# Layer-norm sums of one stage from a fused update and from ScalarE's squares, in place of VectorE's statistics

### Which function is being tuned?

```python
def _layernorm(x, axis=-1, eps=1e-05):
    m = jnp.mean(x, axis=axis, keepdims=True)
    v = jnp.var(x, axis=axis, keepdims=True)
    return (x - m) / jnp.sqrt(v + eps)
...
    x = x + 0.5 * ffn0(_layernorm(x))
    x = x + s4_0(_layernorm(x))
    x = x + 0.5 * ffn0(_layernorm(x))
    x = x + 0.5 * ffn1(_layernorm(x))
    x = x + s4_1(_layernorm(x))
    x = x + 0.5 * ffn1(_layernorm(x))
```

### What does the change do?

For items 23 to 38, whose statistics VectorE took during the conv steps, the mean and the variance are made otherwise. The update that writes the rows such an item reads (updates 7 to 22) becomes a fused operation that also leaves each row's sum. GpSimd multiplies the sum by -1/512, in the step of item n+7. ScalarE squares rows minus mean and accumulates the row sum of squares, in the step of item n+6, right after it normalises item n+5; the squares themselves go into the slot of `normalised` that is overwritten later. GpSimd scales that sum by 1/512, adds epsilon, takes the power and multiplies by minus the mean. VectorE's two operations per item, `bn_stats` and `bn_aggr`, are left out for these sixteen. For the other items GpSimd's two first operations change places.

```diff
+MEAN_AHEAD, SQUARE_AHEAD = 7, 6
...
+SUMMED = range(TILES + STATS_AHEAD, 2 * TILES + STATS_AHEAD)
+assert all(ITEMS[n].x_from[0] == "light" for n in SUMMED)
+FEEDS_SUMMED = {ITEMS[n].x_from[1] - 1: n for n in SUMMED}
...
         def stats_step(dve, n):
+            if n in SUMMED:
+                return
             wait_rows(dve, n)
...
         def aggregate_step(dve, n):
-            dve.wait_ge(stats_raw, n + 1)
+            if n in SUMMED:
+                return
+            dve.wait_ge(stats_raw, counted(n) + 1)
             nc.vector.bn_aggr(mv[:, n % LN_SLOTS, :], bnst[:, n % LN_SLOTS, :]).then_inc(stats_ready, 1)
+
+        def mean_step(pool, n):
+            slot = n % LN_SLOTS
+            pool.wait_ge(light_updated, ITEMS[n].x_from[1])
+            pool.wait_ge(norm_done, n - LN_SLOTS + 1)
+            nc.gpsimd.tensor_tensor(minus_mean[:, slot, :], row_sum[:, ITEMS[n].tile, :], consts[:, 5:6], ALU.mult
+                                    ).then_inc(mean_made, 1)
+
+        def square_step(act, n):
+
+            slot = n % LN_SLOTS
+            act.wait_ge(transposed, n - LN_SLOTS + 1)
+            act.wait_ge(mean_made, summed(n) + 1)
+            nc.scalar.activation(LN[:, slot, :], x_tile(ITEMS[n].tile), ACT.Square, bias=minus_mean[:, slot, :],
+                                 accum_out=square_sum[:, slot, :]).then_inc(squares_summed, 1)
 
         def rstd_step(pool, n):
             slot = n % LN_SLOTS
...
+            if n in SUMMED:
+                pool.wait_ge(squares_summed, summed(n) + 1)
+                nc.gpsimd.tensor_tensor(variance[:, slot, :], square_sum[:, slot, :], consts[:, 6:7], ALU.mult
+                                        ).then_inc(variance_made, 1)
+                pool.wait_ge(variance_made, summed(n) + 1)
+                nc.gpsimd.tensor_tensor(veps[:, slot, :], variance[:, slot, :], consts[:, 0:1], ALU.add
+                                        ).then_inc(eps_added, 1)
...
-            nc.vector.tensor_tensor(xt, sum_bank(n)[:], xt, ALU.add).then_inc(light_updated, 1)
+            if ITEMS[n].number in FEEDS_SUMMED:
+                nc.vector.scalar_tensor_tensor(out=xt, in0=sum_bank(n)[:], scalar=1.0, in1=xt, op0=ALU.mult, op1=ALU.add,
+                                               accum_out=row_sum[:, ITEMS[n].tile, :]).then_inc(light_updated, 1)
+            else:
+                nc.vector.tensor_tensor(xt, sum_bank(n)[:], xt, ALU.add).then_inc(light_updated, 1)
...
             for n in range(PRE):
+                if n + MEAN_AHEAD in SUMMED:
+                    mean_step(pool, n + MEAN_AHEAD)
                 if n + RSTD_AHEAD < PRE:
                     rstd_step(pool, n + RSTD_AHEAD)
...
                 if n + NORM_AHEAD < PRE:
                     norm_step(act, n + NORM_AHEAD)
+                if n + SQUARE_AHEAD in SUMMED:
+                    square_step(act, n + SQUARE_AHEAD)
```

More of the change, by code:

```diff
@@ L23 @@
 FT = (F + P - 1) // P
-CONST_COLUMNS = 5
+CONST_COLUMNS = 7
 BLK = 4
 STATS_AHEAD, RSTD_AHEAD, NORM_AHEAD, XT_AHEAD, BIAS_AHEAD = 7, 6, 5, 4, 1
+MEAN_AHEAD, SQUARE_AHEAD = 7, 6
 LN_SLOTS = 8
@@ L210, in build @@
         minus_mean, _ = sb("minus_mean", [P, LN_SLOTS, 1], F32)
+        row_sum, _ = sb("row_sum", [P, TILES, 1], F32)
+        square_sum, _ = sb("square_sum", [P, LN_SLOTS, 1], F32)
+        variance, _ = sb("variance", [P, LN_SLOTS, 1], F32)
         consts, _ = sb("constant_columns", [P, CONST_COLUMNS], F32)
@@ L324, in build @@
         stats_ready = sem("stats_ready")
+        mean_made = sem("mean_made")
+        squares_summed = sem("squares_summed")
+        variance_made = sem("variance_made")
         eps_added = sem("eps_added")
@@ L409, in quant_number, with counted, summed @@
             return l if l < TILES else l - TILES
+        def counted(n):
+            return n - len([m for m in SUMMED if m < n])
+        def summed(n):
+            return n - SUMMED[0]
         def stats_step(dve, n):
+            if n in SUMMED:
+                return
             wait_rows(dve, n)
@@ L421, in rstd_step @@
+        def square_step(act, n):
[4 more added lines that the diff above has]
+                                 accum_out=square_sum[:, slot, :]).then_inc(squares_summed, 1)
         def rstd_step(pool, n):
             slot = n % LN_SLOTS
-            pool.wait_ge(stats_ready, n + 1)
-            nc.gpsimd.tensor_tensor(minus_mean[:, slot, :], mv[:, slot, 0:1], consts[:, 2:3], ALU.mult
-                                    ).then_inc(mean_negated, 1)
@@ L426, in rstd_step @@
-            nc.gpsimd.tensor_tensor(veps[:, slot, :], mv[:, slot, 1:2], consts[:, 0:1], ALU.add).then_inc(eps_added, 1)
+            if n in SUMMED:
[6 more added lines that the diff above has]
+            else:
+                pool.wait_ge(stats_ready, counted(n) + 1)
+                nc.gpsimd.tensor_tensor(veps[:, slot, :], mv[:, slot, 1:2], consts[:, 0:1], ALU.add
+                                        ).then_inc(eps_added, 1)
+                nc.gpsimd.tensor_tensor(minus_mean[:, slot, :], mv[:, slot, 0:1], consts[:, 2:3], ALU.mult
+                                        ).then_inc(mean_negated, 1)
@@ L429, in rstd_step @@
             pool.wait_ge(rstd_made, n + 1)
-            pool.wait_ge(mean_negated, n + 1)
+            if n in SUMMED:
+                pool.wait_ge(mean_made, summed(n) + 1)
+            else:
+                pool.wait_ge(mean_negated, counted(n) + 1)
             nc.gpsimd.tensor_tensor(nmr[:, slot, :], minus_mean[:, slot, :], rstd[:, slot, :], ALU.mult
@@ L672, in _ @@
             TT = nc.gpsimd.tensor_tensor
-            values = (EPS, -0.5, -1.0, float(np.e), 2.0)
+            values = (EPS, -0.5, -1.0, float(np.e), 2.0, -1.0 / D, 1.0 / D)
             for i, value in enumerate(values):
```

### What did one profiled run look like?

One profiled execution on the slowest core, in us unless ns is written; L12 is line 12 of the kernel. 1 busy time (PEld: TensorE's weight loads), 2 busy tenths in 40 slices (PEclk: granted clock), 3 DMA queues, 4 the chain that ended last, 5 costly groups with the idle time before them and its releaser, 6 DMA issues.

```text
span 927.6 us, 11675 instructions
## 1 busy us (share of the span) xinstructions
PE 880.4 (95%) x4088; PEld 723.7 (78%) x4088; DVE 621.4 (67%) x1054; ACT 315.2 (34%) x518; POOL 372.0 (40%) x729
## 2 busy tenths in 40 slices
PE   3989999689999999999999999999999999999998
PEld 2777887567777788788888887888888778888877
DVE  6778786687898879665556686555566875444452
ACT  4523454643334435222224361222233622222121
POOL 5975356852323235323324353332333542222211
PEclk9989999999999999999999999999999999999999
DMA  9300000027666786554655565555465757666345
GB/s 313 137 0 1 1 1 1 1 113 250 228 217 237 271 295 191 171 182 134 195 153 155 171 189 177 178 149 181 130 189 157 221 145 238 204 204 204 125 139 179
DMA packets 41594, 149.05 MB, mean 161 GB/s; under 512 B 3520, under 2 KB 3776, under 8 KB 40128
## 3 DMA queue, kind: packets, MB, share of 16 engines
q0 software_dynamic: 29040, 100.93, 36.3%
q1 hardware_dynamic: 12496, 47.37, 14.0%
HBM read 118.14 MB, written 30.15 MB: 160 GB/s over the span
## 4 chain that ended last, share of the span: by engine, by line
PE 74%; DVE 14%; POOL 5%; issue 3%; DMA 2%; ACT 2%; SPq 0%; DVEq 0%; ACTq 0%; POOLq 0%
PE front L1369 14%; PE front L1371 13%; PE front L1370 13%; PE acc L1323 6%; PE acc L1325 6%; PE acc L1324 6%; PE front L446 3%; PE acc L1260 3%; PE acc L1259 3%; PE acc L1258 3%; DVE hidden_lo L1189 3%; DVE weight_operands L575 2%; DVE snapshots L1149 2%; POOL x_rows L718 2%; DVE gate_up L1149 1%
## 5 line engine op out<-in xcount | busy, mean ns | idle before, releaser
L1369 PE MATMUL front<-row_operands_hi,weight_operands 128*128 128x512 f32 x616 | 243.4, 395 | 9.0 <-DVE snapshots L1149 8.1
L1371 PE MATMUL front<-row_operands_hi,weight_operands 128*128 128x512 f32 x616 | 240.8, 391 | 0.0
L1370 PE MATMUL front<-row_operands_lo,weight_operands 128*128 128x512 f32 x616 | 240.4, 390 | 0.0
L1369 PEld LDWEIGHTS front<-row_operands_hi,weight_operands 128*128 128x128 f32 x616 | 116.1, 188 | 37.7 <-issue 10.3
L1323 PE MATMUL acc<-down_weights,hidden_hi 128*128 128x512 f32 x352 | 140.1, 398 | 3.6 <-DMA down_weights<-saved_down 1.7
L1149 DVE TENSOR_TENSOR snapshots<-front,snapshots 128x512 f32<-128x512 f32 x132 | 91.0, 689 | 78.3 <-PE front L1371 77.0
L1325 PE MATMUL acc<-down_weights,hidden_lo 128*128 128x512 f32 x352 | 137.3, 390 | 0.0
L1324 PE MATMUL acc<-down_weights,hidden_hi 128*128 128x512 f32 x352 | 137.2, 390 | 0.0
L1371 PEld LDWEIGHTS front<-row_operands_hi,weight_operands 128*128 128x128 f32 x616 | 115.9, 188 | 24.8
L1370 PEld LDWEIGHTS front<-row_operands_lo,weight_operands 128*128 128x128 f32 x616 | 116.2, 189 | 23.4
L788 POOL DMA_DIRECT2D weight_operands<-saved_weights x66 | 48.6, 737 | 185.5 <-PE front L1371 180.6
(11 more groups left out here) (159 smaller groups left out, 1353.9 us busy)
## 6 DMA issues: line engine op xcount, KB each, us to landing
weight_operands<-saved_weights POOLq DMA_DIRECT2D x33, 1280.0 KB, 6.4
down_weights<-saved_down POOLq DMA_DIRECT2D x77, 512.0 KB, 4.1
saved_weights<-weight_operands SPq DMA_DIRECT2D x11, 1792.0 KB, 8.2
weight_operands<-saved_weights POOLq DMA_DIRECT2D x33, 512.0 KB, 4.5
raw_weights<-wgu SPq DMA_DIRECT2D x11, 512.0 KB, 4.5
saved_down<-down_weights SPq DMA_DIRECT2D x11, 512.0 KB, 3.3
x_rows<-x_in SPq DMA_DIRECT2D x3, 1024.0 KB, 13.6
out<-x_rows SPq DMA_DIRECT2D x3, 1024.0 KB, 5.0
```

Of the source, the lines that this page charges most:

```text
L1369: T.matmul(o, wh, xh, start=(j == 0), stop=False)
L1370: T.matmul(o, wh, xl, start=False, stop=False)
L1371: last = T.matmul(o, wl, xh, start=False, stop=(j == 1))
```

### How fast was the old version?

| what | before |
|---|---|
| median of 3 runs | 929.58 us (926.26 to 929.59) |
| profiled execution, its time | 929.4 us |
| profiled execution, its span | 927.6 us |
| TensorE matmul busy | 880.4 us (95%) |
| VectorE busy | 621.4 us (67%) |
| ScalarE busy | 315.2 us (34%) |
| GpSimd busy | 372.0 us (40%) |
| 90 to 110 us: TensorE, VectorE, ScalarE, GpSimd | 20.00, 17.41, 10.41, 8.86 us |
| 110 to 130 us: TensorE, VectorE, ScalarE, GpSimd | 19.50, 16.29, 10.48, 7.92 us |

### What happened to the run time?

Change in run time: +0.8%.

The kernel became slower: 934.94 us (median of 6 runs, 934.5 to 936.06) against 928.63 us before (now a median of 6 runs, 926.26 to 930.02), a ratio over all runs of 1.008 with a 95% interval from 1.0067 to 1.0092; the two medians alone give 1.0068.

A forecast was written before the change was run, and what follows sets the result against it. TensorE set the first convolution stage's pace at 2.33 us an item; a ScalarE-GpSimd circle of 3.0 us would add 0.7 us for about ten items: 929.6 + 7 = 936.6 us. Predicted 936.5 us, 8 times in 10 between 931.5 and 941.

The forecast's parts named there:

- VectorE's relief buys nothing: First convolution stage: removing VectorE's statistics, 0.67 us an item, buys next to nothing, as VectorE isn't in the chain of waits.
- The period of the circle: First convolution stage: square, GpSimd's chain and normalisation take 3.0 us against 2.33 us, so TensorE waits 0.7 us per item.
- GpSimd's four operations with their handovers: Between square and normalisation: three operations of 0.19 us and the power of 0.55 us, 1.12 us, plus five handovers, 0.40 us.
- How many items pay: Of the sixteen items about ten pay in full, 10 x 0.7 = 7 us; the last ones already have a 3.19 us period.
- The delay reaches the end: After the convolution stage everything hangs on TensorE, so the 7 us should reach the end: 929.6 + 7 = 936.6 us.
- The way to no loss: ScalarE's operations overlap and handovers are quicker than counted; the circle closes within some 2.4 us, time stays at 930 us.

### Why was the prediction right?

The main cause of the loss is a circle between ScalarE and GpSimd that the change made one step long. ScalarE squares item n+6 at the end of one pass of its loop and normalises item n+6 in the next; between the two lie four GpSimd operations, one after another. In the trace of the changed kernel one turn takes 3.05 us, against 2.33 us that TensorE needs per item in this stage. With the same work, and the square and the mean that it needs moved one step earlier, the kernel took 928.32 us, as before the change (928.13 us in the same comparison). The mean is not what held it: in the changed kernel no square waited for one. The time was forecast as 936.5 us and came as 934.94 us; about 1.0 us of the difference lies in the kernel before, 928.63 us in six runs where the forecast started from 929.6 us.

- **VectorE's relief buys nothing: right.** It was forecast as worth next to nothing, since the statistics come off an engine that the chain does not pass through. With the sixteen statistics simply left out of the kernel before, it took 928.86 us against 928.13 us, no gain.
- **The period of the circle, forecast as 3.0 us: right, 3.05 us measured, with two terms off in opposite directions.** GpSimd's four operations with their handovers were summed to 1.12 + 0.40 = 1.52 us; the trace has 124.79 - 123.27 = 1.52 us. The square was taken as 0.7 us; it holds the circle for 0.81 us, since ScalarE reads out the accumulator afterwards, an operation of its own of 0.19 us, which the forecast did not have. The normalisation was taken as 0.81 us; only 0.72 us of it count (124.79 to 125.51), since the next square starts 0.09 us before it ends. That the sum came out within 0.05 us is partly luck: these two errors cancel.
- **How many items pay, forecast as about ten at 0.7 us, 7 us in all: right in the sum, 6.77 us in the stage.** By the starts of the transposes in the two traces, eight items pay in full (three before the products that prepare the second filter, five after them), 8 x 0.71 = 5.7 us. Two more, one ahead of each group, pay 0.46 us each, and the rest is 0.2 us. The last three of the sixteen, whose own period is 3.2 us, pay at most 0.04 us each, as forecast.
- **The delay reaches the end: right, less exactly.** 6.77 us of the stage became 5.2 us of span in the two profiled executions and 934.94 - 928.63 = 6.3 us in the medians. In its profile the changed kernel entered the stage 2.62 us earlier and lost 1.05 us after it. In the first part the granted clock differed: 0.83, 0.84 and 0.82 before against 1.00, 0.91 and 0.92 after, in the stretches 20 to 30, 50 to 60 and 60 to 70 us. Over the six traces of this case the arrival goes with the clock of the stretch 60 to 70 us: at 0.75 to 0.82 the stage was entered at 88.89 to 89.75 us, at 0.90 to 0.96 at 86.67 to 87.54 us. One kernel with the squares (with one GpSimd operation less) is in the later group, so the change does not by itself bring the earlier arrival; both kernels without the squares are in it too, and that the change has no part in it is not shown.
- **The way to no loss: it did not come.** It was that ScalarE's operations overlap, the handovers are quicker than counted and the circle closes within 2.4 us. The operations do overlap, but by 0.09 us only, and GpSimd's part with its handovers took the 1.52 us that were counted.

The rival reading, that ScalarE is overloaded, is out. With the square one step earlier ScalarE was busy for 17.09 us of the 20 us from 110 to 130 us, more than the 13.62 us in the slow kernel, and TensorE waited for a normalisation once in the stage, 0.4 us, where it had waited 0.5 us before the change. Two more small GpSimd operations per item, with ScalarE's list unchanged, brought 943.31 us. One operation less shortened the stage by 2.98 us, but the time only to 934.06 us; its profiled execution entered the stage 1.99 us later, with a lower granted clock ahead of it (0.79 against 0.92 from 60 to 70 us). By an estimate from the executions of the kernel before, its lower mean clock over all runs is worth some 0.7 us of the 2.1 us that are missing; the rest is open.

The Trainium skill ("ScalarE: Activation LUTs", section "What ACT_TABLE_LOAD costs") prices an activation with immediate scale and bias at 186 ns + 0.833 ns an element of the row, adds about 93 ns for each operand that is a column of numbers, and lets neighbours overlap by about 93 ns. For 512 elements this gives, as estimates, 612, 706 and 799 ns for none, one and two such operands. The trace agrees within 3%: 597 ns for the plain copy, 708 ns for the square with its bias column, 812 ns for the normalisation with two columns, and an overlap of 0.09 us.

### What carries over to other kernels?

When a step is moved to another engine, write down who waits for whom over one turn of the loop, and count how many steps the turn spans: the sum of latencies around it, divided by that number, is a lower bound on the period, however idle the engines are. Here one more step of lookahead brought the median from 934.94 to 928.32 us, and no operation had to become faster. And work taken from an engine that the chain does not pass through may be worth nothing: here 10.7 us of VectorE's statistics (16 x 0.67 us) were left out, and the time stayed.

### What did the runs show of the hardware?

An activation with an accumulated sum on ScalarE is two operations in the trace: the square of 0.71 us, of which the read of the accumulator overlaps the last 0.09 us, and that read of 0.19 us. VectorE's fused update with a sum costs 690 ns against 688 ns for the plain one, with a read of 83 ns behind it. And a small dose is hard to see in a total: the mean granted clock of TensorE differed between executions of one kernel (0.992 to 0.996 in 19 executions of the kernel before, at 926.14 to 929.86 us), and 2.98 us saved in the stage showed as 0.9 us in the median.
